# First layer of a two-layer graph kernel: x times both input weights in Strassen's form, seven block products per batch

### What does this kernel compute?

```python
mi = einsum('bkd,od->bko', x, Wi)
mj = einsum('bkd,od->bko', x, Wj)
deg = adj.sum(axis=1)
gnn = deg[None, :, None] * (mi + b) + einsum('ij,bjo->bio', adj, mj)
h = layernorm(x + gnn)                                   # layer 0
q, k, v = h @ Wq.T + bq, h @ Wk.T + bk, h @ Wv.T + bv    # 8 heads of 64
scores = where(adj == 0, -inf, q @ k.T * scale)
out = layernorm(h + softmax(scores) @ v @ Wo.T + bo)     # layer 1
```

### What does the change do?

The product of x (256 x 512) with the two weights is taken as a 2 x 2 product of blocks, for Wj and Wi side by side: a block of x is 128 rows x 256, and a block of the weights is 256 x 256 of Wj beside 256 x 256 of Wi, thus a moving operand of 512 columns. The form is Winograd's variant of Strassen's: seven block products of six matmuls each (two chunks of 128, three passes) take the place of eight, so 42 matmuls take the place of 48. The sums of weight blocks are made once. Four sums of x blocks are made per batch on GpSimd, which then splits seven of the eight blocks used into high and low parts. The products are added up partly in three PSUM banks (X, Y, Z), partly by ScalarE (two copies of a bank to SBUF) and VectorE (five additions bank + SBUF to SBUF). The sums give mj and mi in SBUF, from where mj is split (one row on GpSimd) and mi enters h. The PE order of a step changes: scores first, then the seven products, the transposes of both first head pairs, the aggregation, and later k, v and attend in another order; the orders of the other engines and some bank assignments follow. x arrives in blocks, laid out on the host as the transposed x was before.

```diff
...
+    L0_X, L0_Y, L0_Z = 0, 1, 2
+    PRODUCTS = ((1, 0, L0_X), (5, 4, L0_Y), (4, 3, L0_Z), (6, 5, L0_Y), (2, 1, L0_X), (3, 6, L0_Y), (7, 2, L0_Z))
+    NP = len(PRODUCTS)
+    W_ORDER = (0, 3, 4, 5, 1, 6, 2)
+    W_BLOCKS, X_BLOCKS, HD = 7, 8, D // 2
...
-        BANK = {"mj": (0, 1), "mi": (2, 0), "agg": (1, 2), "y": (0, 1), "hT": (2, 0),
-                "q": (1, 2), "k": (0, 1), "v": (2, 1)}
-        w_loaded = {k: sem(f"{k}_loaded") for k in WEIGHTS}
+        BANK = {"agg": (1, 2), "y": (0, 1), "hT": (2, 0), "q": (0, 1), "k": (2, 0), "v": (1, 2)}
...
+                if type(n) is not int or n > 0:
+                    sp.wait_ge(l0_done, NP * n)
+                sp.dma_start(xs_raw[:, 0:4, :, :], xT[n, :, :, :, :]).then_inc(xT_loaded, 16)
...
                 if ahead:
-                    sp.wait_ge(xT_split, b + 2)
                     load_xT(b + 2)
-                sp.wait_ge(read["mi"], R * (b + 1))
-                load_x(b + 1)
+                    sp.wait_ge(mi_added, R * (b + 2))
+                    load_x(b + 2)
                 if y_:
...
+            def sum_x(n):
                 pool.wait_ge(xT_loaded, 16 * (n + 1))
+                x_ = lambda i: xs_raw[:, i, :, :]
+                pool.tensor_tensor(x_(4), x_(0), x_(3), ALU.add).then_inc(xs_summed, 1)
+                pool.tensor_tensor(x_(6), x_(1), x_(0), ALU.subtract).then_inc(xs_summed, 1)
+                pool.wait_ge(xs_summed, 4 * n + 1)
+                pool.tensor_tensor(x_(5), x_(4), x_(1), ALU.subtract).then_inc(xs_summed, 1)
+                pool.wait_ge(xs_summed, 4 * n + 3)
+                pool.tensor_tensor(x_(7), x_(2), x_(5), ALU.subtract).then_inc(xs_summed, 1)
+            def x_high(n, part):
+                blocks = (slice(1, 4), slice(4, 8))[part]
+                size = (blocks.stop - blocks.start) * 2 * P
+                pool.wait_ge(xs_summed, 4 * n + 4)
+                pool.tensor_tensor(xs_hi[:, blocks.start - 1:blocks.stop - 1, :, :].rearrange("p i c n -> p (i c n)"),
+                                   xs_raw[:, blocks, :, :].rearrange("p i c n -> p (i c n)"),
+                                   zero[:, :].to_broadcast([P, size]), ALU.add).then_inc(xs_hi_done, 1)
+            def x_low(n, part):
+                blocks = (slice(1, 4), slice(4, 8))[part]
+                pool.wait_ge(xs_hi_done, 2 * n + part + 1)
+                pool.tensor_tensor(xs_lo[:, blocks, :, :], xs_raw[:, blocks, :, :],
+                                   xs_hi[:, blocks.start - 1:blocks.stop - 1, :, :].bitcast(F32),
+                                   ALU.subtract).then_inc(xs_split, 1)
+            def mj_low_row1(n):
+                pool.wait_ge(mj_hi_done, 2 * n + 1)
+                pool.tensor_tensor(mj_lo[:, 1, :], mj_raw[:, 1, :], mj_hi[:, 1, :].bitcast(F32),
+                                   ALU.subtract).then_inc(mj_row1_split, 1)
...
             def step(b, parity, y_=True, ahead=True):
                 n = b + 1
-                add_bias(n)
                 normalise_odd(b, 0)
                 normalise_odd(b, 1)
+                mj_low_row1(n)
                 root("h", n)
-                if ahead: pool.wait_ge(normed["h"], R * (n + 1))
-                if ahead: xT_high(b + 2)
-                if ahead: split_xT(b + 2)
+                if ahead:
+                    pool.wait_ge(normed["h"], R * (n + 1))
+                    sum_x(b + 2)
                 split_o(b, 0)
+                if ahead:
+                    x_high(b + 2, 0)
+                    x_low(b + 2, 0)
                 split_o(b, 1)
                 normalise_odd(b, 2)
                 normalise_odd(b, 3)
                 if y_: root("out", b - 1)
+                if ahead:
+                    x_high(b + 2, 1)
+                    x_low(b + 2, 1)
+                if ahead: add_bias(b + 2)
                 split_o(b, 2)
                 residual(n, 1 - parity, stored=y_)
                 split_o(b, 3)
...
+            def first_layer(n, i, first=False):
+                xi, wi, bank_ = PRODUCTS[i]
+                if first:
+                    pe.wait_ge(wji_split, W_ORDER.index(wi) + 1)
+                if i < 2:
+                    pe.wait_ge(xs_split, 2 * n + i + 1)
+                if i == 0:
+                    if not first:
+                        pe.wait_ge(read["k"], 2 * n)
+                elif i in (1, 2):
+                    if not first:
+                        pe.wait_ge(read["v"], R * (n - 1) + i)
+                elif i == 3:
+                    pe.wait_ge(l0_summed, 5 * n + 1)
+                elif i == 4:
+                    pe.wait_ge(l0_copied, 2 * n + 1)
+                elif i == 5:
+                    pe.wait_ge(l0_summed, 5 * n + 3)
+                else:
+                    pe.wait_ge(l0_summed, 5 * n + 2)
+                start = i in (0, 1, 2)
+                terms = [(a, w, c) for c in range(2) for a, w in ((xs_hi[:, xi - 1], wji_hi[:, wi]),
+                                                                  (xs_lo[:, xi], wji_hi[:, wi]),
+                                                                  (xs_hi[:, xi - 1], wji_lo[:, wi]))]
+                for j, (a, w, c) in enumerate(terms):
+                    last = pe.matmul(proj[bank_][:, :], a[:, c, :], w[:, c, :, :].rearrange("p k o -> p (k o)"),
+                                     start=(start and j == 0), stop=(j == len(terms) - 1), skip_group_check=True)
+                last.then_inc(l0_done, 1)
+            def aggregate(n):
+                pe.wait_ge(mj_row1_split, n + 1)
+                pe.wait_ge(l0_summed, 5 * n + 5)
+                terms = [(j, half) for j in (1, 0) for half in (mj_hi, mj_lo)]
+                for i, (j, half) in enumerate(terms):
+                    if i == 2:
+                        pe.wait_ge(mj_row0_split, n + 1)
+                    for r in range(R):
+                        last = mm(proj[BANK["agg"][r]][:, :], aT[:, j, r * P:(r + 1) * P], half[:, j, :],
+                                  i == 0, i == len(terms) - 1)
+                        if i == len(terms) - 1:
+                            last.then_inc(done["agg"], 1)
...
             def step(b, parity, y_=True, ahead=True):
                 n = b + 1
-                mj(n, 0)
                 scores(b, 0, not y_)
-                mj(n, 1)
-                mi(n, 0)
-                mi(n, 1)
-                aggregate(n, 0)
-                aggregate(n, 1)
+                for i in range(NP):
+                    first_layer(n, i)
                 transpose_p(b, 0, 0)
                 transpose_p(b, 0, 1)
-                if y_: y(b - 1, 0)
                 transpose_p(b, 1, 0)
                 transpose_p(b, 1, 1)
+                aggregate(n)
+                if y_: y(b - 1, 0)
                 attend(b, 0, not y_)
                 if y_: y(b - 1, 1)
                 transpose_h(n, 0)
...
                 q(n, 0)
                 q(n, 1)
                 k(n, 0)
-                k(n, 1)
                 transpose_p(b, 2, 0)
                 transpose_p(b, 2, 1)
-                v(n, 0)
+                k(n, 1)
                 attend(b, 2)
                 transpose_p(b, 3, 0)
                 transpose_p(b, 3, 1)
+                v(n, 0)
+                attend(b, 3)
                 v(n, 1)
-                attend(b, 3)
...
+            def first_copy(n, i):
+                x_bank = proj[L0_X][:, :].rearrange("p (k o) -> p k o", k=2)
+                if i == 0:
+                    act.wait_ge(l0_done, NP * n + 1)
+                    if type(n) is not int or n > 0:
+                        act.wait_ge(l0_summed, 5 * n)
+                    nc.scalar.copy(l0_x[:, :, :], x_bank).then_inc(l0_copied, 1)
+                else:
+                    act.wait_ge(l0_done, NP * n + 5)
+                    if type(n) is not int or n > 0:
+                        act.wait_ge(hb_ready, n)
+                    nc.scalar.copy(mj_mi[:, :, 0, 0:HD], x_bank).then_inc(l0_copied, 1)
             def mj_high(n, r):
-                copy_hi("mj", n, r, mj_hi[:, r, :], proj[BANK["mj"][r]][:, :])
+                act.wait_ge(l0_summed, 5 * n + (5 if r == 0 else 4))
+                if r == 0:
+                    act.wait_ge(l0_copied, 2 * n + 2)
+                nc.scalar.copy(mj_hi[:, r, :], mj_raw[:, r, :]).then_inc(mj_hi_done, 1)
...
             def step(b, parity, y_=True, ahead=True):
                 n = b + 1
-                mj_high(n, 0)
+                first_copy(n, 0)
                 exponentials(b, 0)
-                mj_high(n, 1)
                 exponentials(b, 1)
                 normalise_even(b, 0)
                 normalise_even(b, 1)
+                mj_high(n, 1)
+                first_copy(n, 1)
+                mj_high(n, 0)
                 pt_high(b, 0, 0, not y_)
                 pt_high(b, 0, 1, not y_)
                 pt_high(b, 1, 0, not y_)
...
                 exponentials(b, 2)
                 o_high(b, 1)
                 q_high(n, 0)
```

(193 more changed lines are left out.)

172 lines of the change are left out of this document (84 added, 88 removed).

### What did one profiled run look like?

How to read it: one execution, slowest core, us unless ns; L and a number is a source line. 1 busy time by engine, 2 the same in 40 slices (tenths; PEclk the granted TensorE clock), 3 DMA queues, 4 the chain that set the end, 5 groups by cost and what they waited for, 6 DMA issues and landing times.

```text
span 3099.7 us, 59624 instructions
## 1 busy us (share of the span) xinstructions
PE 3047.3 (98%) x20480; PEld 2688.8 (87%) x20480; DVE 2035.2 (66%) x5644; ACT 1660.3 (54%) x4487; POOL 1157.2 (37%) x1097
## 2 busy tenths in 40 slices
PE   6999999999999999999999999999999999999996
PEld 5888888888888888888888888888888888888885
DVE  5666666666666666666666666666666666666665
ACT  3555555555555555555555555555555555555554
POOL 3333343333333333433333334334333333343332
PEclk8999999999999999999999999999999999999998
DMA  3101101011011011010110110110101101101000
GB/s 129 35 21 41 40 20 41 24 37 41 20 41 41 20 41 38 23 41 20 41 41 20 41 41 20 41 31 30 41 20 41 41 20 41 41 20 41 27 28 21
DMA packets 73002, 108.36 MB, mean 35 GB/s; under 512 B 3600, under 2 KB 36880, under 8 KB 72976
## 3 DMA queue, kind: packets, MB, share of 16 engines
q1 hardware_dynamic: 72976, 108.02, 10.6%
HBM read 74.46 MB, written 33.55 MB: 35 GB/s over the span
## 4 chain that ended last, share of the span: by engine, by line
PE 97%; DVE 1%; DMA 0%; ACT 0%; issue 0%; POOL 0%; SPq 0%; POOLq 0%; DVEq 0%; ACTq 0%
PE proj L339 73%; PE av L339 8%; PE attn L478 7%; PE attn L466 7%; PE proj L416 2%; DMA hb<-in_w0T 0%; DMA xb<-in_x 0%; ACT probs L612 0%; DVE h L846 0%; DVE pT_lo L793 0%; POOL xb L259 0%; DVE probs L778 0%; DVE wi_lo L898 0%; POOL var_eps_h L273 0%; DVE h L821 0%
## 5 line engine op out<-in xcount | busy, mean ns | idle before, releaser
L612 ACT ACTIVATE probs<-probs,exp_bias 128x256 f32<-128x256 f32 x1024 | 508.8, 499 | 180.3 <-DVE exp_bias L784 180.3
L281 POOL TENSOR_TENSOR oT_lo<-oT,oT_hi 128x256 fp32r<-128x256 f32 x256 | 189.3, 739 | 1040.8 <-ACT oT_hi L643 1040.8
L628 ACT CAST pT_hi<-attn 128x512 fp32r<-128x512 f32 x512 | 275.5, 591 | 457.9 <-PE av L339 253.6
L803 DVE SCALAR_TENSOR_TENSOR oT<-av,bv_cols,o_part 64x256 f32<-64x256 f32 x512 | 243.3, 475 | 379.4 <-ACT o_part L636 291.7
L248 POOL TENSOR_TENSOR probs<-probs,row_inv 128x512 f32<-128x512 f32 x256 | 263.7, 1040 | 454.1 <-DVE row_inv L789 454.1
L793 DVE TENSOR_TENSOR pT_lo<-attn,pT_hi 128x512 fp32r<-128x512 f32 x512 | 327.3, 681 | 120.5 <-ACT pT_hi L628 118.5
L636 ACT COPY o_part<-av 64x512 f32<-64x512 f32 x256 | 149.3, 583 | 479.9 <-PE av L339 478.3
L778 DVE CUSTOM_DVE_ANT_0 probs<-attn,mask_add 128x256 f32<-128x256 f32 x1024 | 372.0, 420 | 13.4 <-issue 3.3
L339 PE MATMUL proj<-mj_hi,wq_hi 128*128 128x256 f32 x1024 | 289.0, 282 | 1.5 <-DVE mj_lo L738 1.5
L339 PE MATMUL proj<-mj_hi,wq_lo 128*128 128x256 f32 x1024 | 288.9, 282 | 0.0
L339 PE MATMUL proj<-mj_lo,wq_hi 128*128 128x256 f32 x1024 | 288.7, 282 | 0.0
(11 more groups left out here) (98 smaller groups left out, 8633.0 us busy)
## 6 DMA issues: line engine op xcount, KB each, us to landing
xT_raw<-in_xT SPq DMA_DIRECT2D x64, 512.0 KB, 4.6
xb<-in_x SPq DMA_DIRECT2D x64, 512.0 KB, 5.3
out<-hb SPq DMA_DIRECT2D x64, 512.0 KB, 3.3
probs<-in_w0T SPq DMA_DIRECT2D x1, 1024.0 KB, 6.8
hb<-in_w0T SPq DMA_DIRECT2D x1, 1024.0 KB, 8.9
probs<-in_wqT SPq DMA_DIRECT2D x1, 1024.0 KB, 5.1
hb<-in_wkT SPq DMA_DIRECT2D x1, 1024.0 KB, 5.9
probs<-in_wvT SPq DMA_DIRECT2D x1, 1024.0 KB, 5.2
```

Of the source, the lines that this page charges most:

```text
L281: pool.tensor_tensor(oT_lo[:, g, :], oT[:, :], oT_hi[:, g, :].bitcast(F32), ALU.subtract).then_inc(o_split, 1)
L612: last = nc.scalar.activation(e, e, ACT.Exp, bias=exp_bias[:, g % 2, s:s + 1], scale=SCALE, accum_out=row_sum[:, g % 2, s:s + 1])
L628: nc.scalar.copy(pT_hi[:, i, :, :], attn[2 * (g % 2) + i][:, :].rearrange("p (k q) -> p k q", k=R)).then_inc(pt_hi_done, 1)
L803: last = V.scalar_tensor_tensor(out=oT[i * HALF:(i + 1) * HALF, :], in0=av[0:HALF, i * N:(i + 1) * N], scalar=bv_cols[:, 2 * g + i:2 * g + ...
```

### How fast was the old version?

| | before |
|---|---|
| time, median of 3 runs | 3103.09 us (3101.38 to 3103.33) |
| profiled execution: time, span | 3101.49 us, 3099.7 us |
| PE, matmul | 3047.3 us busy, 98% |
| PEld, weight load | 2688.8 us, 87% |
| DVE, VectorE | 2035.2 us, 66% |
| ACT, ScalarE | 1660.3 us, 54% |
| POOL, GpSimd | 1157.2 us, 37% |
| mean granted TensorE clock | 0.993 |

### What was expected?

The prediction took TensorE's matmul stream to bound the loop: 3103 us, minus 88 for removed matmuls, plus 16 for loop idle time, plus 8 for start-up, gave 3039 us. It predicted 3038 us, range 3018 to 3082.

### Faster or slower?

New time over old: 0.9785, so faster.

The changed kernel takes 3035.83 us (median, 3034.48 to 3037.3) against 3103.01 us before: 67.2 us less, ratio 0.9785 (95% interval 0.9773 to 0.9798). The forecast of 3038 us, range 3018 to 3082, holds.

A forecast was written before the change was run, and what follows sets the result against it.

The forecast's parts named there:

- TensorE's stream sets the time: Whole loop: the chain of waits runs 97% on TensorE, so only a shorter matmul stream shortens the run.
- six matmuls of 512 columns: First-layer product: six matmuls fewer per batch save 1.40 us, 88 us over 63 steps.
- 0.25 us of new idle time: Loop step: estimated new waits of TensorE from the changed order, 16 us in all.
- the fourth and sixth products: Block products in the loop: they wait for VectorE sums standing behind maxima of 0.42 us a piece.
- the transposes of h: After the aggregation: they come sooner, with low parts of the probabilities put before the sum, so waits may arise.
- busy time on VectorE costs nothing and order may: Loop: no helper engine is near full; most waits end some tenths of a microsecond before TensorE arrives.
- four more operations of 0.69 us: VectorE per batch: five bank sums added, one of two mj splits' PSUM reads lost; about four operations more.
- 8 us for eleven passes: Start-up: seven weight-block splits and four sums at half of 2.29 us, instead of two at 2.29; about 8 us more.
- 1.6 us of waits per step: Loop, slower case: every handover to VectorE and back stalls TensorE, 101 us lost, about 3124 us; chance of slower 0.08.

### Why was the prediction right?

**What bounds the kernel.** The prediction said that TensorE's stream sets the time and that six matmuls of 512 columns, 1.40 us, leave each step. Shown. With six matmuls of a batch left out of the old kernel and nothing else changed, it took 3014.2 us against 3103.0, and a step 46.03 us against 47.43. This is the main cause of the measured 67.2 us: 88.8 us come from 384 matmuls that are gone, and 21.7 us are given back. The new order of the step brings nothing by itself: with the six matmuls put back, the new form took 3115.2 us, 12 to 13 us more than the old. Its step then takes 47.45 us against 47.43, so the loss is not in the loop but ahead of it.

**What is given back in the loop.** The prediction put 0.25 us of new idle time on a step, 16 us in all. It did not show how it came to this figure. Measured against the old kernel without the six matmuls, a step is 0.16 us longer, 9.5 us over 61 steps. The place was also another one. The prediction named the fourth and sixth products, which wait for bank sums, and the transposes of h. In the trace the 42 product matmuls run without a gap (9.89 us), and the transposes of h follow y at once (1062.39, 0.24 us after y's last matmul began). The wait is at the aggregation, for the low part of the first row tile of mj, and costs 0.14 us of a step. Moving that one VectorE operation ahead of an addition that nobody waits for at that point took a step from 46.18 to 46.04 us and the kernel from 3035.8 to 3025.0 us, 10.9 us, of which 8.8 are the steps'. So this step of the prediction missed: it had left out that mj's first row tile now goes through a last sum, a rounding on ScalarE and the low part, one after the other, with the addition in between.

**Why the low part was late.** The addition in front of it reads both its tensors from SBUF and takes 1.17 us in a step of the changed kernel while GpSimd subtracts its own row, 0.74 us otherwise. In both runs where it began after GpSimd had ended it took 0.74 to 0.75 us, and the wait was gone. In one of them it had also been moved behind the low part. In the other, with the six matmuls put back, VectorE's order was that of the changed kernel, and the low part still began as soon after the last sum (1.45 us, and 1.46 where it had been moved; 1.70 in the changed kernel). So the order alone does not make the low part late; the addition ahead of it does so only where it meets GpSimd's row. Either is enough: the low part moved up, or an addition that begins when GpSimd has ended.

**That the sums are free.** The prediction said that busy time on VectorE costs nothing and order may, with some tenths of a microsecond to spare. Shown for the loop: with the six matmuls put back, a step with the five sums in it took 47.45 us, against 47.43 without them. How little is to spare is shown for the first sum, in the changed kernel:

```profile
1045.45 0.69 DVE L943 TENSOR_TENSOR mj_mi<-proj,l_x 128x512 f32<-128x512 f32 x1 [0.88 <-PE proj L459]
```

```profile
1046.48 0.39 PE L459 MATMUL proj<-wji_hi,xs_hi 128*128 128x512 f32 x1
```

It ends at 1046.14, and the fourth product starts at 1046.48, 0.34 us later. With this sum made twice, 0.69 us more, the kernel took 33.7 us longer, 0.53 us per step, at 77% of VectorE. The five sums fit, and the first has little to spare.

**VectorE's busy time.** The prediction counted four more operations of 0.69 us, 2.8 us per batch. Over the run it was busy 281 us more (2316.6 against 2035.2), 4.4 us per batch. Three groups that GpSimd slows in part took 107 us more: the bias of the exponent (43.5 to 99.7 us), the additions of mi (96.1 to 121.7) and the last normalisation (64.1 to 89.6). The weight passes of the start-up took some 15 us more, and some groups took less. In the loop none of that cost time, apart from the addition above.

**The start-up.** The prediction had 8 us for eleven passes over weight blocks of 1,024 elements in place of two of 2,048. The third batch reaches its transposes of h 8.7 us later than before (138.7 against 130.0 us), with the matmuls that these batches save already in it. Against the old kernel without the six matmuls it is 10.1 us later (128.6), and with the matmuls put back it is 12.0 us later than before (142.0). So the term was too small: 10 to 12 us. It took each pass at 1.15 us, half of 2.29, 12.6 us for eleven; they took 19.4 us. The first three come while GpSimd splits the first x, and the two engines slow each other: GpSimd's passes there take 2.9 and 3.2 us, against 1.9 and 2.4 on average. Timeline of VectorE and GpSimd in the changed kernel:

```profile
10.08 1.64 DVE L1063 TENSOR_TENSOR t_raw<-w_raw 128x1024 f32<-128x1024 f32 x1 [10.08 <-DMA w_raw<-in_w0T]
...
11.64 2.91 DVE L1077 TENSOR_TENSOR wji_lo<-w_raw,wji_hi 128x1024 fp32r<-128x1024 f32 x1
...
13.54 3.23 POOL L305 TENSOR_TENSOR xs_lo<-xs_raw,xs_hi 128x1024 fp32r<-128x1024 f32 x1
14.47 3.38 DVE L1066 TENSOR_TENSOR t_raw<-w_raw,t_raw 128x1024 f32<-128x1024 f32 x1
...
20.11 1.22 DVE L1068 TENSOR_TENSOR t_raw<-w_raw 128x1024 f32<-128x1024 f32 x1
```

A pass over 1,024 elements is 1.22 us alone and 1.6, 2.9 and 3.4 us when it meets GpSimd's. The prediction also left out the waits of the first batch's products: TensorE begins at 14.6 us and not at 12.4, and then waits 2.7 us for a weight block and 3.1 us for a sum, 8.0 us together, with nothing else to run. TensorE's mean granted clock is 0.86 of full speed over the first 60 us in both kernels, and 0.91 against 0.93 over the first 140. No run took these parts one by one, so how the 10 to 12 us divide among them stays open.

**How near the sum came.** The prediction added 24 us for all that the change brings, 16 in the loop and 8 ahead of it; the price measured is 21.7 us. The loop cost less than foreseen, by some 6 us, and the start-up 2 to 4 us more. Part of the closeness of 3038 to 3035.8 us is thus luck: two errors of opposite sign.

**The way it could have been slower.** 1.6 us of waits per step, 3124 us, did not come about: each sum ran under the product that followed, and only one handover of the loop was late, by 0.14 us.

### What carries over to other kernels?

Where TensorE runs without gaps, cut the matmuls and price the rest by slack, not by busy shares: here 1.40 us of matmuls per step were worth 1.40 us, five new VectorE sums cost nothing that shows in the loop (0.02 us of a step at equal matmuls), and a sixth at the wrong place cost 0.53 us. After such a change, look at the waits of the weight-load queue as well as at the matmul rows: a wait that cost 0.14 us in every step, 8.8 us of the run, is listed only there. Price what runs once as well: the weight passes and the waits around them cost 10 to 12 us, more than the loop lost. Put the operation that TensorE waits for ahead of the ones that nobody does, or keep what stands ahead of it clear of GpSimd.

### What did the runs show of the hardware?

A late operand can show on the weight-load queue while the matmul rows stay full. The changed kernel has TensorE 98% busy by matmuls with or without the wait in each step (2974.3 of 3032.9 us, and 2964.4 of 3022.9 us with the low part first); the queue lists it 63 times. The Trainium skill, page Perfetto Trace Analysis, section Identifying the Most-Contended Engine, says that TensorE's matmul busy share is not a good measure of how close a kernel is to roofline, because matmuls are pipelined. The trace agrees in so far as the share stayed at 98% while 10.9 us could be taken out.

VectorE and GpSimd can slow each other. An operation on 4 elements shows it best; groups by line, first the kernel before, then after (count, busy us, mean ns, idle before):

```profile
L784 DVE TENSOR_SCALAR exp_bias<-row_max 128x4 f32<-128x4 f32 x256 | 43.5, 170 | 8.9
```

```profile
L904 DVE TENSOR_SCALAR exp_bias<-row_max 128x4 f32<-128x4 f32 x256 | 99.7, 389 | 8.9
...
L957 DVE TENSOR_TENSOR mj_mi<-proj,mj_mi 128x512 f32<-128x512 f32 x64 | 44.3, 692 | 50.2 <-PE proj L459 50.2
```

The operation on 4 elements went from 170 to 389 ns on average: about half of them still take 170 ns, and those beside a GpSimd pass up to 784. The last normalisation went from 544 to 740 ns. Not every operation is slowed. The sum that reads one of its operands from PSUM (L957) kept its 0.69 us in each step, though GpSimd's row runs beside it. And the statistics of the last normalisation, which read one tensor, in SBUF, kept theirs: 675 ns on average in the changed kernel. Timeline of two of them, 1.27 us together, with GpSimd beside the first and part of the second:

```profile
1025.76 1.05 POOL L317 TENSOR_TENSOR probs<-probs,row_inv 128x512 f32<-128x512 f32 x1
1025.90 1.27 DVE L991 BATCH_NORM_STATS2 stats_out<-hb 128x6 f32<-128x512 f32 x2
```

The Trainium skill, page GPSIMD Engine Reference, section Specifications, has GpSimd's SBUF interfaces shared with VectorE, in contention with instructions of VectorE in a two-port mode or with two SBUF inputs. The trace agrees for two SBUF inputs: the mi addition (0.74 us alone, 1.17 beside GpSimd) and the weight passes were slowed, and the sum with one operand in PSUM and the statistics with one input were not. The operation on 4 elements and the last normalisation read one tensor and were slowed; no run here shows in which mode they ran.
